# A new prologue for a kernel of pixel-to-pixel attention over 480 feature maps

## The edit

SyncE's issue order becomes: test features, pairs 0 and 1, temperature, labels, pairs 2 to 10, the label and root stores, the broadcasts, then pairs 16 to 19 and the two tables, which get a semaphore of their own. ScalarE issues pairs 11 to 15. TensorE sums the squares of pairs 0 to 11 and of the test features straight from the squared tiles (`row`), pairs 6 to 11 into another bank, `n_next`, which VectorE copies to `n_sum` later. VectorE scales the test features and pair 0 into PSUM, from which ScalarE rounds and VectorE takes the rests; GpSimd scales from pair 1 on. Squares of pairs 12 to 15 and the roundings of pairs 0 to 2 are interleaved.

```diff
@@ -40,6 +40,10 @@
...
+FIRST = 2 * U
+NEAR = 11
...
@@ -170,9 +174,13 @@
...
+        te_first, first_pair, first_rk = psum[0][:, 0:2, 0:PIX], psum[0][:, 2:4, 0:PIX], psum[1][:, 0, 0:PIX]
+        n_next = psum[1][:, 1, 0:JP]
...
-        const_in, lab_in, te_in, x_in = sem("const_in"), sem("lab_in"), sem("te_in"), sem("x_in")
+        const_in, tables_in, lab_in, te_in, x_in = sem("const_in"), sem("tables_in"), sem("lab_in"), sem("te_in"), sem("x_in")
...
@@ -187,6 +195,7 @@
...
             sem(k) for k in ("paired", "summed_up", "lined", "evened", "mixed", "inverted", "certified", "blended"))
+        laid, first_scaled, carried = sem("laid"), sem("first_scaled"), sem("carried")
...
@@ -276,29 +285,31 @@
...
                 sp.sem_inc(done, many)
+            sp.dma_start(te_raw, te_v[0]).then_inc(te_in, 16)
+            load(0, 0, 0)
+            load(1, 1, 0)
             sp.dma_start(tempc[:, :], temp.rearrange("(o t) -> o t", o=1).broadcast_to((P, 1))).then_inc(const_in, 16)
-            sp.dma_start(te_raw, te_v[0]).then_inc(te_in, 16)
-            sp.dma_start(up[:, :, :], c_up.rearrange("p (k y) -> p k y", k=3)).then_inc(const_in, 16)
-            sp.dma_start(ways[:, :, :].rearrange("p k x -> p (k x)"), c_along.broadcast_to((WL, 5 * GX * UPS))).then_inc(const_in, 16)
-            for q in range(U):
-                load(q, q, 0)
             labels_of(lab_first, 0)
-            for q in range(U, RAW - 2):
-                load(q, q, 0)
-            sp.wait_ge(lab_sum, 1)
-            for q in range(RAW - 2, RAW):
+            for q in range(2, NEAR):
...
             keep_roots(0, 0, 7)
+            sp.wait_ge(rk_out, 64)
+            spread_test(0)
+            spread(0, 0)
+            spread(1, 0)
...
                 spread_labels(q, 0)
-            sp.wait_ge(rk_out, 64)
-            spread_test(0)
-            for q in range(SPREAD):
-                if q >= RK:
-                    sp.wait_ge(mulled, q - RK + 1)
-                spread(q, 0)
+            spread(2, 0)
+            spread(3, 0)
+            sp.wait_ge(laid, 1)
+            spread(4, 0)
+            for q in range(SQUARE, RAW):
+                load(q, q, 0)
+            sp.dma_start(up[:, :, :], c_up.rearrange("p (k y) -> p k y", k=3)).then_inc(tables_in, 16)
+            sp.dma_start(ways[:, :, :].rearrange("p k x -> p (k x)"), c_along.broadcast_to((WL, 5 * GX * UPS))).then_inc(tables_in, 16)
+            sp.wait_ge(first_scaled, 1)
...
@@ -396,7 +407,7 @@
...
                 act.wait_ge(te_rkb_in, n * 16 + 16)
-                act.wait_ge(const_in, 48)
+                act.wait_ge(const_in, 16)
...
@@ -416,12 +427,23 @@
...
             square_test(0)
-            for q in range(SQUARE):
+            for q in range(FIRST):
                 square(q, q, 1)
+                if NEAR <= q + 5 < SQUARE:
+                    act.dma_start(raw[q + 5], tr_v[q + 5, 0]).then_inc(tr_in[q + 5], 16)
             heat_test(0)
-            round_test(0, 0)
-            for q in range(ROUND):
-                round_up(q, q)
+            act.wait_ge(rkb_in[0], 16)
+            act.copy(first_rk, rkb[0][:, :]).then_inc(laid, 1)
+            act.wait_ge(te_scaled, CC)
+            act.copy(te_hi[:, 0:CC * PIX].rearrange("p (c k) -> p c k", c=CC), te_first).then_inc(te_rounded, 1)
+            square(FIRST, FIRST, 1)
+            act.wait_ge(first_scaled, 1)
+            act.copy(hi[0], first_pair).then_inc(rounded, 1)
+            square(FIRST + 1, FIRST + 1, 1)
+            round_up(1, 1)
+            for q in range(FIRST + 2, SQUARE):
+                square(q, q, 1)
+            round_up(2, 2)
...
@@ -505,6 +527,7 @@
...
                     pool.wait_ge(evened, n + 2)
+                    pool.wait_ge(tables_in, 32)
...
@@ -538,15 +561,18 @@
...
             pool.sem_inc(blended, 2)
-            add_test(0)
-            for q in range(SQUARE):
+            pool.sem_inc(mulled, 1)
+            scale(1, 1, 1)
+            pool.wait_ge(added, FIRST)
+            add(FIRST, FIRST)
+            add(FIRST + 1, FIRST + 1)
+            pool.wait_ge(rest, 2)
+            scale(2, 2, 1)
+            for q in range(FIRST + 2, SQUARE):
                 add(q, q)
-            for q in range(TSC):
-                scale(q, q, 1)
-            for c in range(CC):
-                rest_test(0, 0, c)
-            for q in range(TSC, SCALE):
-                scale(q, q, q // RK + 1)
+            scale(3, 3, 1)
...
@@ -591,7 +617,11 @@
...
                 if step == 0:
-                    dve.wait_ge(normed, b + 1)
+                    if isinstance(b, int) and b == 0:
+                        dve.wait_ge(added, U)
+                        dve.wait_ge(te_added, 1)
+                    elif not isinstance(b, int):
+                        dve.wait_ge(normed, b + 1)
...
@@ -673,15 +703,27 @@
...
             dve.sem_inc(summed, SUMMED0)
-            dve.wait_ge(const_in, 48)
+            dve.wait_ge(const_in, 16)
...
                 inverse_root(0, step)
+            dve.wait_ge(te_heated, 1)
             for c in range(CC):
-                scale_test(0, c)
-            for q in range(REST):
-                take_rest(q, q)
+                dve.tensor_tensor(te_first[:, c, :], te_raw[:, c, :], te_bank, ALU.mult).then_inc(te_scaled, 1)
+            dve.wait_ge(laid, 1)
+            dve.tensor_tensor(first_pair, raw[0], first_rk.rearrange("p (o k) -> p o k", o=1).broadcast_to((P, CC, PIX)),
+                              ALU.mult).then_inc(first_scaled, 1)
+            dve.wait_ge(added, FIRST)
+            dve.tensor_copy(n_sum, n_next).then_inc(carried, 1)
+            dve.wait_ge(te_rounded, 1)
+            te_at = slice(0, CC * PIX)
+            dve.tensor_tensor(te_lo[:, te_at].rearrange("p (c k) -> p c k", c=CC), te_first,
+                              te_hi[:, te_at].bitcast(F32).rearrange("p (c k) -> p c k", c=CC), ALU.subtract).then_inc(te_ready, CC)
+            dve.wait_ge(rounded, 1)
+            dve.tensor_tensor(lo[0], first_pair, hi[0].bitcast(F32), ALU.subtract).then_inc(rest, 1)
+            take_rest(1, 1)
+            dve.wait_ge(carried, 1)
...
@@ -727,8 +769,7 @@
...
                     pe.wait_ge(te_added, test + 1)
-                if not (isinstance(b, int) and b == 0):
-                    pe.wait_ge(root, b * RSQ)
+                pe.wait_ge(root, b * RSQ)
...
@@ -738,6 +779,14 @@
...
+            def row(of, to, r, first):
+                for c in range(CC):
+                    for g in range(4):
+                        mm = pe.matmul(to[32 * g:32 * g + 32, :], first[:, :] if r == 0 and c == 0 else hots[:, 31 - r:63 - r],
+                                       of[:, c, g * JP:(g + 1) * JP], start=(r == 0 and c == 0), stop=(r == U - 1 and c == CC - 1))
+                return mm
...
@@ -757,6 +806,7 @@
...
                 pe.wait_ge(summed_up, n + 2)
+                pe.wait_ge(tables_in, 32)
...
@@ -766,10 +816,18 @@
...
             pe.sem_inc(lined, 1)
-            pe.wait_ge(const_in, 48)
             pe.wait_ge(inited, 10)
-            norm(0, 0, 0)
-            norm(1, U, None)
+            pe.sem_inc(normed, 2)
+            for q in range(FIRST):
+                pe.wait_ge(squared, q + 1)
+                row(sq[q % 2], n_next if q >= U else n_sum, q % U, first6 if q >= U else first7).then_inc(added, 1)
+                if q == 0:
+                    pe.wait_ge(te_squared, 1)
+                    row(te_sc, n_sum, U, None).then_inc(te_added, 1)
+            pe.wait_ge(carried, 1)
+            pe.wait_ge(rest, 1)
...
                     q, n = n2 * TWO + s, n2 * 2 + par

```

## What the kernel has to compute

```python
tr = tr / jnp.sqrt(jnp.einsum('bij,bij->bj', tr, tr))[:, None, :]
te = te / jnp.sqrt(jnp.einsum('bij,bij->bj', te, te))[:, None, :]
sim = jnp.einsum('bij,bik->bjk', te, tr)
sim = sim.reshape(nseq, p2, nmem, p2).transpose(2, 0, 1, 3)
labels_down = _bilinear(train_labels, (wf, hf)).reshape(nmem, nseq, p2)
p = jax.nn.softmax(softmax_temp * sim, axis=3)
pmt_down = jnp.einsum('mnij,mnj->mni', p, labels_down).reshape(nmem, nseq, wf, hf)
pmt = _bilinear(pmt_down, (wl, hl))
mean = jnp.mean(pmt, axis=0, keepdims=True)
std = jnp.std(pmt, axis=0, ddof=1, keepdims=True)
certainty = jnp.exp(ALPHA / (1.0 + std ** 2) - ALPHA)
return certainty * mean + test_scores
```

## Where the time went without the edit

| what | value |
|---|---|
| time, median of 3 runs (lowest to highest) | 2748.98 us (2748.96 to 2750.47) |
| the profiled execution: its own time, its span | 2748.28 us, 2746.1 us |
| granted TensorE clock, mean over the span | 0.996 of full speed |
| busy TensorE matmul, weight load | 2673.6 us (97%), 2204.8 us (80%) |
| busy VectorE, ScalarE, GpSimd | 2130.8 us (78%), 2114.9 us (77%), 1894.6 us (69%) |
| DMA | 520.35 MB, mean 189 GB/s |
| chain that ended last, TensorE's share | 97% |

### Its profile

One profiled execution on the slowest core, in us unless ns is written; L12 is line 12 of the kernel. 1 busy time (PEld: TensorE's weight loads), 2 busy tenths in 40 slices (PEclk: granted clock), 3 DMA queues, 4 the chain that ended last, 5 costly groups with the idle time before them and its releaser, 6 DMA issues.

```text
span 2746.1 us, 59786 instructions
## 1 busy us (share of the span) xinstructions
PE 2673.6 (97%) x15694; PEld 2204.8 (80%) x15694; DVE 2130.8 (78%) x5412; ACT 2114.9 (77%) x4905; POOL 1894.6 (69%) x1252
## 2 busy tenths in 40 slices
PE   2999999999999999999999999999999999999996
PEld 2888888888888888888888888888888888888885
DVE  3777787878877788777777878787778877887785
ACT  4777777777777777777777777777777777777775
POOL 6676766767667676776767667676676767667675
PEclk9999999999999999999999999999999999999998
DMA  7766667676666766667666766666667676676764
GB/s 237 194 190 189 179 190 204 184 197 182 187 184 184 193 194 195 194 188 198 190 192 175 196 196 188 193 184 184 184 182 203 193 192 190 181 210 187 192 175 129
DMA packets 246165, 520.35 MB, mean 189 GB/s; under 512 B 40872, under 2 KB 175888, under 8 KB 245753
## 3 DMA queue, kind: packets, MB, share of 16 engines
q1 hardware_dynamic: 245753, 515.80, 67.5%
HBM read 512.18 MB, written 3.52 MB: 188 GB/s over the span
## 4 chain that ended last, share of the span: by engine, by line
PE 97%; DMA 1%; issue 1%; POOL 1%; SPq 0%; DVE 0%; POOLq 0%; ACT 0%; DVEq 0%; ACTq 0%
PE banks L753 92%; PE banks L736 4%; DMA labd<-lab_down 1%; DMA raw_all<-L_conv_train_labels 0%; PE banks L765 0%; POOL tsc_all L482 0%; DMA rkb<-rkd 0%; SPq L224 0%; POOL te_lo L493 0%; POOL prods L499 0%; POOL terms L512 0%; DVE lo_all L612 0%; SPq L233 0%; DVE gram L665 0%; DVE lab_rows L625 0%
## 5 line engine op out<-in xcount | busy, mean ns | idle before, releaser
L636 DVE CUSTOM_DVE_ANT_0 banks<-banks,labb 121x484 f32<-121x484 f32 x1920 | 1269.7, 668 | 547.8 <-ACT banks L389 542.0
L389 ACT ACTIVATE banks<-banks 121x484 f32<-121x484 f32 x1920 | 1077.9, 561 | 579.0 <-PE banks L753 576.3
L753 PE MATMUL banks<-hi_all,te_hi 128*121 128x484 f32 x3840 | 1472.3, 383 | 23.7 <-POOL te_lo L493 23.6
L753 PE MATMUL banks<-lo_all,te_hi 128*121 128x484 f32 x3840 | 1465.9, 382 | 0.0
L476 POOL TENSOR_TENSOR sumsq<-sq_all 128x484 f32<-128x484 f32 x496 | 611.6, 1233 | 813.5 <-DVE lo_all L612 796.1
L753 PE MATMUL banks<-hi_all,te_lo 128*121 128x484 f32 x3840 | 1154.6, 382 | 0.0
L482 POOL TENSOR_TENSOR tsc_all<-raw_all,rkb 128x968 f32<-128x968 f32 x484 | 1106.8, 2287 | 10.5 <-DMA rkb<-rkd 10.5
L753 PEld LDWEIGHTS banks<-hi_all,te_hi 128*121 128x121 f32 x3840 | 700.3, 182 | 177.7 <-issue 37.9
L753 PEld LDWEIGHTS banks<-hi_all,te_lo 128*121 128x121 f32 x3840 | 699.8, 182 | 143.1
L753 PEld LDWEIGHTS banks<-lo_all,te_hi 128*121 128x121 f32 x3840 | 699.8, 182 | 140.3
L612 DVE TENSOR_TENSOR lo_all<-tsc_all,hi_all 128x968 fp32r<-128x968 f32 x482 | 630.9, 1309 | 2.1 <-ACT hi_all L377 2.0
(11 more groups left out here) (54 smaller groups left out, 482.2 us busy)
## 6 DMA issues: line engine op xcount, KB each, us to landing
raw_all<-L_conv_train_feats SPq DMA_DIRECT2D x500, 484.0 KB, 7.2
rkb<-rkd SPq DMA_DIRECT2D x485, 242.0 KB, 6.9
labb<-labd SPq DMA_DIRECT2D x482, 228.8 KB
te_both<-L_conv_test_feat SPq DMA_DIRECT2D x17, 484.0 KB, 8.3
te_both<-L_conv_train_labels SPq DMA_DIRECT2D x32, 226.9 KB, 3.7
rkd<-rk_rows SPq DMA_DIRECT2D x260, 2.8 KB
te_rkb<-rkd SPq DMA_DIRECT2D x17, 242.0 KB, 5.7
one<-quotd SPq DMA_DIRECT2D x68, 58.6 KB
```

Of the source, the lines that this page charges most:

```text
L389: act.activation(bank, bank, ACT.Exp, accum_out=column(den, par, s, t)).then_inc(exped, 1)
L636: dve.tensor_tensor_reduce(out=s_bank[(s * JT + t) % BANKS], in0=s_bank[(s * JT + t) % BANKS], in1=labb[s % LAB][:, :], scale=1.0, scalar=0.0,
L753: mm = pe.matmul(s_bank[(s * JT + t) % BANKS], te_part(te, par, c, t), part[:, c, :], start=(k == 0), stop=(k == 5))
```

## Measured

New time over old: 0.9953, so close to no change.

The changed kernel took 2736.33 us (median of 4 runs, 2735.68 to 2738.23) against 2749.05 us before: ratio 0.9953, 95% interval 0.9941 to 0.9965, so 12.7 us faster. The forecast was 2734 us, with a range of 2729 to 2740. The profiled execution took 2736.42 us, its span is 2733.9 us, 12.2 us less than before.

What follows compares the result with a forecast made beforehand. TensorE was taken to bound the kernel, waiting only before its first score; an earlier root, shorter DRAM round trip and shorter factor-to-score stretch bring that score from 53.95 to 38.7 us, 15 us kept: 2734 us, range 2729 to 2740.

Steps and rivals of the forecast that it cites:

- TensorE sets the end: Whole kernel: TensorE bounds it, so the change wins only the time by which the first score comes before 53.95 us.
- TensorE waits only once: Whole kernel: TensorE waits 23.7 us ahead of its first score, and nothing worth counting later.
- The root: Prologue, sixth pair's square to root store: root begins near 18 us, store near 21.7, 3.4 us earlier.
- The round trip through DRAM: Prologue, label store to broadcast: 5 us plus some 5.5 us; test features' factor near 32.5 us instead of 42.27.
- Store and landing: First part of the DRAM round trip: estimated 5 us, with only pairs up to 10 in front on that queue.
- The broadcast: Second part of the DRAM round trip, after store and landing: estimated some 5.5 us.
- From the factor to the first score: Prologue's last stretch: some 6.2 us instead of 11.7 through GpSimd; first score near 38.7 us.
- all of it at the end: Kernel's end: the first score's whole 15 us gain was expected to remain, giving 2734 us.
- the rival named in the forecast: Loops short of data, costing TensorE 0.28 us at each of 80 later groups: about 2756 us; slower given 0.03.

## Looking back

### Why the forecast held, and the step that missed

The kernel got 12.7 us faster because its first score starts 17.6 us earlier (36.37 us instead of 53.95), and it did not get 17.6 us faster because TensorE then lost 5.0 us in its loop, 4.5 of them around the loop's turns. The forecast was an earlier start by 15 us, all of it kept: 2734 us, against 2736.33 measured. That the time came so close is in part luck, as two errors had opposite signs: the start came 2.3 us earlier still than forecast (36.37 us, not 38.7), and 5.4 us were given back behind it. Either one alone, 2731.7 or 2739.4 us, would still lie in the range.

- That TensorE sets the end, so that only the first score's time counts, was right as far as it went: in all seven kernels the time less the first score and less seven turns of the loop is 362.3 to 363.3 us. That TensorE waits only once left out the end, where it waits 16.7 us for VectorE ahead of its last products before the change, and 17.1 us after it.
- The root. It was put at 18 us for its start and 21.7 for its store, by sums that TensorE takes straight from the squares; measured 17.77 and 21.32.
- The round trip through DRAM. Store and landing were put at 5 us, measured 5.36 (21.32 to 26.68). The broadcast was put at 5.5 us, from the row of the pairs' roots; that of the test features took 5.33 until the factor began before (36.94 to 42.27) and 3.24 now (26.68 to 29.92). So this term was 2.3 us too large. A likely reason is that the label broadcasts, which were issued ahead of the test features' broadcast, now follow it: the stretch took 3.13 us with the order of transfers alone changed, and 3.15 us with all 20 loads back in front and the broadcasts in the new order. The place of the label broadcasts was not changed by itself.
- From the factor to the first score: forecast 6.2 us, measured 6.45.
- The step that missed is "all of it at the end". The change puts 208 more TensorE records ahead of the loop (104 products, 104 weight loads), and with them the loop's head lies elsewhere in TensorE's program: behind 448 instructions instead of 241. The profile shows gaps at the turns, such as 0.59 us behind the eleventh product of a pass, put down to no engine. Moving the head by 48 idle semaphore increments, to 496, removed them: 2731.94 us, and 2332.20 us for seven turns, as before the change (2332.22; 2336.70 with it). Giving the kernel before the same 448 instructions ahead of its head, by 207 such increments, brought the gaps to it (2337.06 us for seven turns), although its prologue and its transfers were the old ones; it took 2760.62 us, as the increments also held its first score back by 7.13 us. So the loss comes with the head's place, not with the earlier start; the rival named in the forecast, loops short of data at each group of six pairs, is not what happened.

That the wait has to do with the supply of instructions shows in the profile's count of instruction packets, here of the kernel before and of the changed one (packets, MB, share of 16 engines):

```profile
q8 instruction: 143, 2.34, 0.4%
...
q8 instruction: 151, 2.47, 0.4%
```

One packet is 16.4 KB. The three kernels without the loss (the one before, the same with the new order of transfers alone, whose head lies behind 240 instructions, and the changed one with 48 increments) moved 143, 143 and 144 of them, the four with it, all with their head behind 448, moved 151 each: eight more, as many as the loop has passes. Giving the kernel before the 207 increments on TensorE alone also raised the count from 143 to 151, so this queue carries TensorE's instructions. A packet is moved just behind the jump in both kernels: in the changed one within 2375.0 to 2376.2 us, behind the jump at 2374.0 and ahead of the gap's end at 2377.41, and in the kernel before within 2387.7 to 2389.0 us, where no gap follows. So a fetch alone makes no gap. That the gap comes when the instructions at hand run out first is argued, not shown.

The Trainium skill says in "Runtime: NRT & Kernel Launch", section "Instruction fetch mechanics", that instructions come in blocks of 256 (16 KiB), and that a jump out of the blocks at hand has to wait for a fetch. By that rule, a head close in front of a block's end would get few instructions from its first block. The traces agree with the block's size (16.4 KB) and in that heads at 240, 241 and 496, which is 240 and 256 more, are alike while 448 is not. But counted from the program's first TensorE instruction, 240, 241 and 496 lie 15 or 16 ahead of a block's end and 448 lies 64 ahead, and the gap comes about 26 instructions behind the head. So the rule fits only if the blocks begin elsewhere, and why the loss comes at 448 stays open.

What brings the earlier start: no part alone. With the order of transfers alone the first score came 10.15 us earlier and the kernel took 2738.92 us. With all 20 loads back ahead of the stores, and everything else as changed, it came 9.62 us earlier (2742.91 us): with the store behind loads of pairs not needed yet, the broadcast that waits for it came 10.39 us after it, instead of 4.38. With GpSimd's old scaling put back it came 10.04 us earlier (2743.11 us). These gains do not add up, as each of the three kernels has the new order or a part of it, and all parts shorten one chain. TensorE's sums bring nothing without the new scaling: on top of the new order, with the old scaling, they moved the root's store 3.31 us forward (25.19 to 21.88) and the first score not at all (43.80 and 43.91). With the new scaling, and without the sums, nothing was run.

The smaller losses: the first three pairs took 18.07 us instead of 17.55, and 0.38 us more pass behind the last sums, 0.4 of it in TensorE's wait for VectorE. In the first three pairs the first products take 0.60 us or more and the later ones 0.38; the changed kernel has 11 slow ones, the kernel before 7, and the kernel before with 207 increments 15, with 18.89 us for the three pairs. What sets their number was not tested.

### What to carry to other kernels

In a kernel that one engine bounds from its first piece of work to its last, follow the chain to that first piece, and look for small transfers that queue behind large ones nobody needs yet: here the new order of transfers alone brought the first piece 10.15 us earlier. After a change ahead of a long loop, compare the time of one pass of the loop before and after, not only the prologue: a loop whose code did not change can still take longer. Gaps behind the same record of each pass, which no engine explains, call for moving the loop's head by some idle instructions, put where the engine waits anyway; the profile's count of instruction packets is a second sign (151 with the gaps, 143 or 144 without). They must fit into that wait: 48 did, 207 outlasted it by 7.13 us.

### What the runs showed of the hardware

- Where a loop's head lies cost 4.5 us over seven turns of 333 us each, in a loop with about 4,200 TensorE instructions, and 48 instructions ahead of it took that away. With the loss, eight more packets of 16.4 KB came on the queue of TensorE's instructions (151 against 143).
- A semaphore increment on TensorE is not free: 207 of them filled the time from the last sum to the first score, 30.7 us in the list of waits, which is 148 ns each at most.
- Issued behind all 20 loads of 484 KB on the same queue, a store of roots, 2.8 KB a piece, took 10.37 us to land. With the last nine of them behind it or on ScalarE's queue, the broadcast that waits for it was issued 2.50 to 4.38 us after it.
